# Causal masks in sixteen small products, and an earlier rotation of the keys, in a twelve-layer kernel

### What does this kernel compute?

```python
x = x + 0.5 * L0_ffn(layernorm(x)); x = x + L0_attn(layernorm(x)); x = x + 0.5 * L0_ffn(layernorm(x))   # causal softmax
x = x + 0.5 * L1_ffn(layernorm(x)); x = x + L1_attn(layernorm(x)); x = x + 0.5 * L1_ffn(layernorm(x))   # gated
x = x + 0.5 * L2_ffn(layernorm(x)); x = x + L2_attn(layernorm(x)); x = x + 0.5 * L2_ffn(layernorm(x))   # softmax, no mask
x = x + 0.5 * L3_ffn(x);            x = x + L3_attn(x);            x = x + 0.5 * L3_ffn(x)              # causal softmax

# causal softmax: 32 heads of 16
scores = jnp.where(tril, einsum('bqhd,bkhd->bhqk', rope(q), rope(k)) * scale, finfo.min)
ctx = einsum('bhqk,bkhd->bqhd', softmax(scores), v)

# gated layer, per head of 128: y = gated scores times v, normed over the head
y = y / sqrt(mean(y ** 2) + eps) * gnorm_w
y = y * silu(hidden @ Wg.T)
out = y @ Wo.T
```

### What was edited?

The causal masks are written by sixteen products of 32 rows and 32 columns in place of four of 128 x 128: each of four banks gets four products, whose row block turns with bank and column block, and for that there is one mask per bank with its row blocks turned. The masks are built later, by GpSimd near the end of the first layer, and TensorE waits for them ahead of layer 1. The ones for the norms are in a region of another tile and are set ahead of the gated layer. In odd groups of that layer VectorE rotates the keys ahead of the product with the gate, and TensorE's output products wait for each half of their input by itself.

```diff
-        ones = sb("ones", P)[:, :]
+        ones = fa[:, 9216:9216 + P]
-        mask_qk = sb("mask_qk", P, BF16)[:, :]
-        mask_kq = sb("mask_kq", P, BF16)[:, :]
+        masks = [sb(f"mask{i}", P, BF16)[:, :] for i in range(4)]
...
             def pre(l):
+                if l == 1:
+                    pe.wait_ge(S["consts"], 2)
...
-            E.link(pool.memset(ones, 1.0))
             E.link(pool.tensor_copy(identb, ident))
-            E.link(pool.memset(mask_qk, 0.0))
-            E.link(pool.memset(mask_kq, 0.0))
-            E.link(pool.affine_select(out=mask_qk, in_=mask_qk, compare_op=ALU.is_ge, fill=MASKED, base=0,
-                                      pattern=[[-1, P]], channel_multiplier=1))
-            E.link(pool.affine_select(out=mask_kq, in_=mask_kq, compare_op=ALU.is_ge, fill=MASKED, base=0,
-                                      pattern=[[1, P]], channel_multiplier=-1))
...
+            def causal_masks():
+                for i in range(4):
+                    E.link(pool.memset(masks[i], 0.0))
+                    by = 1 if i < 2 else -1
+                    for r in range(4):
+                        at = masks[i][32 * r:32 * (r + 1), :]
+                        ins = pool.affine_select(out=at, in_=at, compare_op=ALU.is_ge, fill=MASKED, base=-by * 32 * ((r - i) % 4),
+                                                 pattern=[[by, P]], channel_multiplier=-by)
+                        if (i, r) != (3, 3):
+                            E.link(ins)
+                ins.then_inc(S["consts"], 1)
             for n in range(4):
                 newton(0, n)
+                if n == 3:
+                    causal_masks()
                 straight("l0a", 5 * n, 5 * n + 5 if n < 3 else None)
...
             L = 4
+            E.link(pool.memset(ones, 1.0))
...
                         queries(b)
+                        if g % 2:
+                            keys(b)
                         if step:
                             finish(step - 1)
-                        keys(b)
+                        if g % 2 == 0:
+                            keys(b)
...
-                    for at, mask, on in ((0, mask_kq, LAG <= slot < LAG + 64), (2, mask_qk, 0 <= slot < 64)):
-                        for j in range(2 if on else 0):
-                            pe.matmul(PS[:, at + j, :].rearrange("p (a k) -> p a k", a=2)[:, :, 0:P], identb,
-                                      mask.rearrange("p (a k) -> p a k", a=1).broadcast_to([P, 2, P]), start=True, stop=False,
+                    banks = ([0, 1] if LAG <= slot < LAG + 64 else []) + ([2, 3] if 0 <= slot < 64 else [])
+                    for to in range(4):
+                        for bank in banks:
+                            r = slice(32 * ((to + bank) % 4), 32 * ((to + bank) % 4 + 1))
+                            pe.matmul(PS[32 * to:32 * (to + 1), bank, :].rearrange("p (a k) -> p a k", a=2)[:, :, 0:P], identb[r, r],
+                                      masks[bank][r, :].rearrange("p (a k) -> p a k", a=1).broadcast_to([32, 2, P]), start=True, stop=False,
                                       skip_group_check=True)
...
-                    E.need("fh", 2)
-                    E.need("fl", 2)
                     for c in range(TT):
+                        E.need("fh", c + 1)
+                        E.need("fl", c + 1)
                         E.sig(product(PS[:, 2 + 4 * c, :], [(fhl[:, a, c, h, :], wo1[b_][:, h, :])
```

### Where does the old version spend its time?

The page is one execution under the profiler, slowest core; times in us unless marked ns, Lnnn a source line. Parts: engine busy times, 40 slices in busy tenths (PEclk is TensorE's granted clock), DMA queues, the critical chain, the costliest instruction groups (busy, mean ns, idle before and its releaser), DMA issues.

```text
span 2237.0 us, 34462 instructions
## 1 busy us (share of the span) xinstructions
PE 1978.5 (88%) x13302; PEld 1565.2 (70%) x13302; DVE 1312.4 (59%) x2707; ACT 1030.5 (46%) x1835; POOL 710.1 (32%) x979
## 2 busy tenths in 40 slices
PE   3778898796799999999999999878899979899987
PEld 3655665675687788778877887656677747677765
DVE  4478765365556666666666666554656624756653
ACT  2323344351355655655556556633455534344442
POOL 5619997373013222222222222156000225000001
PEclk9867999796899999999999999989999979989998
DMA  2100000110112121211111112012000111000001
GB/s 93 39 1 2 1 2 2 35 48 19 32 38 67 38 67 43 62 48 57 48 57 48 58 48 57 19 38 67 1 2 2 36 33 38 1 2 2 2 2 38
DMA packets 45666, 72.29 MB, mean 32 GB/s; under 512 B 4768, under 2 KB 14112, under 8 KB 45504
## 3 DMA queue, kind: packets, MB, share of 16 engines
q1 hardware_dynamic: 34480, 51.65, 7.4%
q10 hardware_dynamic: 10544, 17.83, 2.8%
q0 software_dynamic: 480, 0.60, 0.1%
HBM read 67.44 MB, written 2.23 MB: 31 GB/s over the span
## 4 chain that ended last, share of the span: by engine, by line
PE 65%; DVE 15%; issue 6%; ACT 5%; POOL 4%; DMA 3%; ACTq 1%; SPq 0%; DVEq 0%; POOLq 0%
PE PS L1600 38%; PE PS L1829 4%; PE PS L1950 4%; PE PS L1811 3%; PE PS L1793 2%; PE PS L1719 2%; ACT fa L958 2%; PE PS L1775 2%; DVE small L1264 2%; PE PS L1887 2%; ACTq L1011 1%; PE PS L1958 1%; PE PS L1961 1%; PE PS L1959 1%; DVE fa L1477 1%
## 5 line engine op out<-in xcount | busy, mean ns | idle before, releaser
L1600 PE MATMUL PS<-wC,xT 128*128 128x256 f32 (+2 forms) x1776 | 303.9, 326 | 8.0 <-DVE xT L1358 4.5
L1600 PEld LDWEIGHTS PS<-wC,xT 128*128 128x128 f32 x1776 | 259.4, 199 | 34.5 <-issue 10.1
L958 ACT ACTIVATE fa<-PS 128x384 f32<-128x384 f32 (+1 forms) x384 | 181.1, 525 | 215.5 <-PE PS L1796 215.3
L1264 DVE TENSOR_REDUCE small<-PS 128x3 f32<-128x384 f32 (+1 forms) x384 | 213.4, 598 | 101.2 <-PE PS L1775 98.6
L1600 PE MATMUL PS<-wC 128*128 128x512 f32 x768 | 195.4, 410 | 7.8 <-POOL wC L803 7.8
L638 POOL CAST wC<-stage 128x512 fp32r<-128x512 f32 x97 | 62.1, 640 | 418.6 <-PE PS L1600 239.9
L1600 PEld LDWEIGHTS PS<-wC 128*128 128x128 f32 x768 | 145.9, 190 | 52.7 <-issue 23.5
L803 POOL TENSOR_TENSOR wC<-fa,wC 128x512 fp32r<-128x512 f32 x64 | 86.4, 1372 | 292.7 <-ACT wC L1068 292.7
L1600 PE MATMUL PS<-xT,wC 128*128 128x256 f32 x1152 | 150.9, 290 | 5.3 <-issue 3.3
L1600 PEld LDWEIGHTS PS<-xT,wC 128*128 128x128 f32 x1152 | 143.1, 194 | 13.1 <-issue 10.7
L1600 PE MATMUL PS<-rt,wC 128*128 128x256 f32 x1152 | 149.6, 288 | 0.0
(11 more groups left out here) (273 smaller groups left out, 3935.3 us busy)
## 6 DMA issues: line engine op xcount, KB each, us to landing
fa<-scratch_G ACTq DMA_DIRECT2D x66, 256.0 KB, 4.3
stage<-in_w_l1a_q SPq DMA_DIRECT2D x32, 256.0 KB, 3.4
stage<-in_w_l1a_g SPq DMA_DIRECT2D x32, 256.0 KB, 3.2
stage<-in_w_l1a_o SPq DMA_DIRECT2D x32, 256.0 KB, 2.9
stage<-in_w_l1a_kv SPq DMA_DIRECT2D x17, 256.0 KB, 3.1
stage<-in_w_l2a SPq DMA_DIRECT2D x12, 256.0 KB, 2.6
stage<-in_w_l3a SPq DMA_DIRECT2D x12, 256.0 KB, 2.7
x<-in_x SPq DMA_DIRECT2D x4, 512.0 KB, 10.2
```

What stands on the lines that cost most here:

```text
L958: E.sig(act.activation(V.pt[:, 2 * (i % 2) + j, 0:cols], PS[:, j, 0:cols], ACT.Exp, scale=c["scale"]), "pt")
L1264: E.sig(dve.tensor_reduce(nm[:, o_ % 2, 0:n, h:h + 1].rearrange("p t h -> p (t h)"), PS[:, 2 + j, 0:384 if c["causal"] else 512].rearrange ...
L1600: ins = pe.matmul(dst, a, b_, start=(i == 0), stop=(i == len(terms) - 1), skip_group_check=True)
```

### How fast was the old version?

| what | us |
|---|---|
| median of 3 runs (2238.17 to 2243.29) | 2241.01 |
| the profiled execution | 2238.83 |
| its span | 2237.0 |
| TensorE busy in the span | 1978.5 (88%) |
| VectorE busy | 1312.4 (59%) |
| ScalarE busy | 1030.5 (46%) |
| GpSimd busy | 710.1 (32%) |

### What was expected?

TensorE was taken to work almost without a break in the gated layer; in the causal layers TensorE or the loop of scores, maxima and exponentials was the limit. Sum: 2241 - 11 (keys) - 10 (masks) = 2220 us, range 2202 to 2250.

### Faster or slower?

New time over old: 0.9866, so faster.

| what | before | after |
|---|---|---|
| median, us | 2239.59 (4 runs, 2237.82 to 2243.29) | 2210.35 (4 runs, 2209.21 to 2210.66) |
| profiled span, us | 2237.0 | 2208.5 |
| mean granted TensorE clock | 0.929 | 0.923 |

The ratio is 0.9866, with a 95% interval of 0.9849 to 0.9883: 29 us less. On another chip the same two kernels measured 2237.84 and 2205.66 us, ratio 0.9862 (0.9846 to 0.9879).

A forecast was written before the change was run, and what follows sets the result against it.

The forecast's parts named there:

- The keys ahead of the gate's product: Gated layer, odd groups: keys rotated first end about 1.2 us earlier, ending TensorE's wait of 12.6 us; 11 us won.
- The waits by half: Gated layer's output products: starting near 1358.9, they need GpSimd's second half only 3 us later, so the later gate product is hidden.
- The masks' length: Causal layers: sixteen small products take about 0.45 us a slot instead of 0.53 us; 0.08 us won, 10 us in all.
- The strongest way to be wrong: Causal masks: sixteen load-product pairs take 0.79 us instead of 0.53 us, costing 33 us; time 2263 us; slower given 0.22.
- Both causal layers alike: Masks lie inside the loop of scores, maxima and exponentials in two causal layers, so their length counts in all 128 slots.
- Building the masks later: GpSimd: building the masks later costs it some 8 us by estimate, in a stretch where it idles.

### Why was the prediction right, and which of its terms were off?

The forecast was 2220 us, in 2202 to 2250 us; it measured 2210.35 us. The direction held, and the gain lies where the forecast looked for it, except in one of the three layers that it counted; the sum came out as 29 us in place of 21 us.

**The main cause.** The gated layer is 16.2 us shorter (873.7 to 857.5 us), because in its odd groups TensorE no longer waits for the keys and starts the outputs on the first half of their input; the last causal layer is 12.4 us shorter (257.9 to 245.4 us), because sixteen mask products on sixteen different 32 x 32 places of the array run side by side and take 0.26 us in place of 0.54 us. With the masks alone the kernel took 2222.1 us against 2237.4 us, so that 15 us belong to them and the small rest, and the remaining 14 us to the gated layer. The gated layer's unchanged code took 871.3 us in that kernel and 873.7 us before, so its gain is 14 to 16 us.

**The keys ahead of the gate's product: 11 us forecast, 14 to 16 us measured.** The forecast was that the keys, rotated first, would be ready before TensorE needs them, and that the later product with the gate would be hidden by waiting for its halves one by one. The mechanism held: a step inside an odd group was 26.3 to 26.5 us long (one 27.2 us) and is 25.3 to 25.4 us, while the steps inside even groups stay at 28.2 us. The waits by half are no small matter: with both halves waited for at once, TensorE waited about 1.1 us in each odd step, the layer took 878.1 us, longer than before, and the kernel 2231.4 us. What was mis-sized is the wait, which was taken from the list of waits (12.6 us). The list counts from the end of the product before, and the profile models that end: from the start of the last product ahead of the scores to the start of the scores it was 17.0 us in the 16 odd steps together and is 1.9 us, and the steps became 14.4 us shorter. The outputs' waits by half won another 2.0 us at the layer's end (from the last values to the end of the last output it was 19.6 us and is 17.6 us), which the forecast left out.

**The masks' length: 0.45 us a slot forecast, 0.26 us measured.** The forecast reasoned from the four column tiles of the value products that places run side by side, but put most of that gain back for sixteen loads and a change of tiling. The row for the sixteen masks shows the sixteen loads within 0.14 us, and the next product 0.26 us after the first mask. The strongest way to be wrong, that sixteen pairs keep the value products' pace of 0.79 us, was far off. When the same sixteen products were put on four places only, the masks took 0.57 us and the last causal layer 259.7 us: the places make the gain, not the smallness. The Trainium skill, TensorEngine Tiling (Array Packing), section Tiling Modes, says that different tiles can load weights and multiply in parallel; these two runs agree, 0.26 us with sixteen tiles and 0.57 us with four. The Trainium skill, TensorEngine Tiling (Array Packing), says in the same section that a change of tiling mode drains the engine; here the step from four transposes to the first mask grew from 0.44 to 0.53 us. Such a step behind products on the whole array stands in about a dozen slots of the last causal layer, so it is about 1 us of the difference between 18 us of shorter masks and a layer that is 12.4 us shorter. The rest was not taken apart; one slot of 3.16 us is as long after as before, with its value products starting 2.37 us after the masks in both.

**Both causal layers alike: this step failed.** The forecast counted 128 slots, 64 in each causal layer, and let the masks' length count in each. The last layer gained 12.4 us, the first 1.0 us. The masks did become shorter there (0.54 to 0.26 us), and at the same clock so did the slots: the steps from one slot's first mask to the next slot's through which the granted clock was at its higher level (2.4 GHz) both before and after became 0.21 us shorter each in the first layer (26 of 69, 5.6 us together) as in the last (57 of 69, 11.8 us together). Two things take the rest back. First, GpSimd dequantizes the next layer's weights during the first causal layer and ends its fourth block at 379.9 us in both kernels; before, TensorE came to those weights 0.7 us later, after the change 8.2 us earlier, and it waited, 11.6 us in two waits. The forecast read the wait list of before, which had no such line, and didn't look for how near the other engine's end lay. Second, the clock, for which the forecast had no term: with half of GpSimd's dequantization left out TensorE waited for none of it, and still the layer took 269.3 us with the small masks and 270.0 us with the old, at a granted clock of 0.77 and 0.86. Between the levels of 2.4 and 1.2 GHz that is about 124 us at the low level against 76 us (twice the missing share, times the layer's length). In those two kernels the 43 steps at one and the same level in both are 10.8 us shorter with the small masks, and the other 26, in which the clock differs, 10.1 us longer. So the gain is there and is given back where the clock is low. In the last causal layer the clock stayed at 0.93 to 0.95 in all kernels, and there the gain was seen. That the shorter masks are what brings the clock down in the first layer is argued, and not shown: kernels with the same code up to there had 0.75 to 0.80, and each figure is of one execution.

**Luck.** For the masks in both causal layers the forecast was 10 us, and 13.4 us were measured. That the two are near is luck: the masks were shorter than forecast in one layer, and almost nothing was won in the other.

**Building the masks later** cost nothing that shows, as forecast: GpSimd built them from 92.1 to 101.2 us, and TensorE entered the layer that needs them at 112.6 us. Up to the first mask it took 121.9 us before and 121.7 to 123.6 us in the six kernels that build them later.

**What stays open** is why the clock falls in some slots of the first causal layer in one kernel and not in another. The kernel before gains 8.8 us there when GpSimd's work is halved, though TensorE waited for none of it. VectorE's busy time falls by 7 us (189.8 to 182.9 us), but that is not where the gain lies: the 33 steps at the higher clock in both became 0.6 us shorter together and the 8 at the lower 0.1 us, and the other 28, in which the clock differs, 8.2 us.

### What carries over to other kernels?

Small products that only fill a bank took half the time of the full ones when each had its own 32 x 32 place of the array (0.26 against 0.54 us), and no less when they shared four places (0.57 us), so spread rows as well as columns. When work is moved ahead on one engine, look at what it pushes back, and let the consumer wait for the pieces it uses, not for the whole: here the first without the second made the layer 4 us longer, and both together 16 us shorter. Before a gain is multiplied over layers, look in each for another engine that ends just before it is needed: a wait that isn't in the list of before may be 0.7 us away. And compare stretches at the same granted clock before a gain is called lost.

### What did the runs show of the hardware that was not expected?

- Sixteen loads and sixteen products of 256 columns on sixteen places took 0.26 us from first to next, 16 ns for each pair, where one product of 256 columns on the whole array took 0.11 us by the spacing of the masks before. Four row blocks wrote the same bank within that time.
- The granted clock over the first causal layer was 0.75 to 0.80 in the five executions with sixteen-place masks, and 0.84 to 0.86 in the three with longer masks (old ones or four places). One slot with the small masks took 2.73 us at the higher level in the changed kernel and 4.86 us at the lower in the kernel with half of the dequantization left out.
- Some operations of VectorE were much shorter with GpSimd half as busy. Two groups of the first causal layer in the kernel before, and in it with half of the dequantization left out (line, operation, count, busy us, mean ns, idle before):

```profile
L1269 DVE TENSOR_TENSOR small<-small 128x8 f32<-128x8 f32 x16 | 4.9, 305 | 0.6
L1308 DVE TENSOR_TENSOR fa<-fa 128x512 f32<-128x512 f32 x7 | 5.9, 837 | 0.2
```

```profile
L1269 DVE TENSOR_TENSOR small<-small 128x8 f32<-128x8 f32 x16 | 2.7, 171 | 0.6
L1308 DVE TENSOR_TENSOR fa<-fa 128x512 f32<-128x512 f32 x7 | 4.8, 692 | 0.2
```

  Both have two inputs in SBUF. The Trainium skill, SBUF — State Buffer, section Who interferes with whom, says that VectorE and GpSimd contend for a shared pair of ports, which one instruction holds to its end; the 305 and 171 ns agree with that, and no run here separates the port from other causes.
